# A two-layer graph network: fewer gathers in the prologue, one load for 103 rows of dst, and a transposition moved from the first to the second layer

**Trace summary.** How to read it: one execution, slowest core, us unless ns; L and a number is a source line. 1 busy time by engine, 2 the same in 40 slices (tenths; PEclk the granted TensorE clock), 3 DMA queues, 4 the chain that set the end, 5 groups by cost and what they waited for, 6 DMA issues and landing times.

```text
span 2179.5 us, 38681 instructions
## 1 busy us (share of the span) xinstructions
PE 1546.4 (71%) x10412; PEld 1373.2 (63%) x10412; DVE 1333.6 (61%) x5925; ACT 130.0 (6%) x322; POOL 1592.2 (73%) x1672
## 2 busy tenths in 40 slices
PE   1877777877788678678756777767677677776764
PEld 1766666666667566566546666666666666665764
DVE  2855665656656665666336566676666566666666
ACT  3000000000000000000010000000000000000000
POOL 5777777777777777777377777777777777777772
PEclk9877877778867896886768888888888888888887
DMA  3444443444444444444255555555555555555551
GB/s 97 141 115 109 130 122 111 130 113 111 131 112 118 124 121 117 116 121 113 63 137 144 148 146 145 146 145 147 146 146 147 144 149 145 142 148 146 148 140 51
DMA packets 190065, 279.26 MB, mean 128 GB/s; under 512 B 78083, under 2 KB 123290, under 8 KB 190027
## 3 DMA queue, kind: packets, MB, share of 16 engines
q0 software_dynamic: 66560, 163.68, 28.0%
q1 hardware_dynamic: 103774, 100.66, 16.0%
q10 hardware_dynamic: 19693, 14.48, 2.3%
HBM read 263.98 MB, written 14.69 MB: 128 GB/s over the span
## 4 chain that ended last, share of the span: by engine, by line
POOL 45%; PE 21%; issue 18%; DMA 10%; DVE 2%; POOLq 0%; SPq 0%; ACT 0%; DVEq 0%; ACTq 0%
POOL ring L205 28%; POOL ring L804 18%; PE ps L894 8%; DMA ring<-table,src_slot 7%; PE ps L896 4%; PE ps_agg L692 4%; PE ps_agg L907 3%; DMA ring<-in_x_dram,src_slot 2%; DMA x_blk<-in_x_dram 1%; DVE S L861 0%; PE ps L471 0%; DMA src_slot<-in_src_dram 0%; PE ps L473 0%; PE ps L392 0%; PE ps L393 0%
## 5 line engine op out<-in xcount | busy, mean ns | idle before, releaser
L804 POOL DMA_INDIRECT ring<-table,src_slot x832 | 798.4, 960 | 285.4 <-issue 245.5
L205 POOL DMA_INDIRECT ring<-in_x_dram,src_slot x832 | 792.8, 953 | 266.5 <-issue 250.8
L692 PE MATMUL ps_agg<-S,ring 128*128 128x128 f32 x3328 | 528.3, 329 | 248.2 <-DMA ring<-in_x_dram,src_slot 211.9
L894 PE MATMUL ps<-ring,ident 128*128 128x128 f32 x1664 | 485.0, 383 | 292.9 <-DMA ring<-table,src_slot 274.1
L692 PEld LDWEIGHTS ps_agg<-S,ring 128*128 128x128 f32 x3328 | 496.9, 239 | 286.8 <-DMA ring<-in_x_dram,src_slot 229.2
L894 PEld LDWEIGHTS ps<-ring,ident 128*128 128x128 f32 x1664 | 346.2, 258 | 310.6 <-issue 216.7
L573 DVE SCALAR_TENSOR_TENSOR act_out<-ps,bcast 128x128 f32<-128x128 f32 x832 | 190.1, 286 | 258.7 <-PE ps L896 258.5
L896 PE MATMUL ps<-q_win,ST 128*128 128x128 bf16 x2496 | 347.9, 262 | 0.0
L896 PEld LDWEIGHTS ps<-q_win,ST 128*128 128x128 bf16 x2496 | 269.5, 122 | 28.7
L861 DVE TENSOR_SCALAR S<-iota_w,rel,weight 128x128 f32<-128x128 f32 x832 | 223.0, 362 | 6.4 <-ACT weight L579 5.0
L907 PE MATMUL ps_agg<-S,ring 128*128 128x128 f32 x1664 | 209.4, 280 | 3.5 <-DVE S L861 3.5
(11 more groups left out here) (113 smaller groups left out, 1057.0 us busy)
## 6 DMA issues: line engine op xcount, KB each, us to landing
ring<-in_edge_attr_dram SPq DMA_DIRECT2D x103, 512.0 KB, 3.5
rel_bc<-rel_rows SPq DMA_DIRECT2D x104, 256.0 KB, 3.5
ring<-in_x_dram,src_slot POOLq DMA_INDIRECT x832
ring<-table,src_slot POOLq DMA_INDIRECT x832
q_win<-q_parts SPq DMA_DIRECT2D x104, 96.0 KB, 2.2
table<-tab_blk ACTq DMA_DIRECT2D x26, 242.0 KB
q_parts<-q_blk ACTq DMA_DIRECT2D x26, 181.5 KB
src_slot<-in_src_dram SPq DMA_DIRECT2D x206, 4.0 KB
```

Source lines behind the costliest of these rows:

```text
L205: nc.gpsimd.indirect_dma_start(out=ring[:, u, j * D:(j + 1) * D], out_offset=None, in_=x, in_offset=bass.IndirectOffsetOnAxis(ap=src_slot[ ...
L692: last = nc.tensor.matmul(ps_agg[u % 2][:, at:at + W], ring[:, u, lhs_at + j * D:lhs_at + (j + 1) * D], S[:, u, j, :], start=j == 0, stop= ...
L804: nc.gpsimd.indirect_dma_start(out=ring[:, u, 2 * j * D:2 * (j + 1) * D], out_offset=None, in_=table, in_offset=bass.IndirectOffsetOnAxis( ...
L894: nc.tensor.matmul(cols, ident[:, :], ring[:, u, (2 * j + 1) * D:(2 * j + 2) * D], start=True, stop=False)
```

**Old kernel.**

| what | value |
| --- | --- |
| time, median of 3 executions | 2185.76 us (2181.37 to 2186.88) |
| the profiled execution: its time, its span | 2181.37 us, 2179.5 us |
| GpSimd (POOL) busy | 1592.2 us (73%) |
| TensorE (PE) busy | 1546.4 us (71%) |
| VectorE (DVE) busy | 1333.6 us (61%) |
| ScalarE (ACT) busy | 130.0 us (6%) |
| DMA, mean over the span | 128 GB/s |
| granted TensorE clock, mean | 0.81 |

**Task.**

```python
def _L0_gnn_ref(nfeats, efeats, src, dst, W_msg_w, W_msg_b, W_app_w, W_app_b):
    msg_in = jnp.concatenate([nfeats[src], efeats], axis=-1)
    msg = msg_in @ W_msg_w.T + W_msg_b
    msg_sum = jax.ops.segment_sum(msg, dst, num_segments=N_NODES)
    deg = jax.ops.segment_sum(jnp.ones((msg.shape[0],), msg.dtype), dst, num_segments=N_NODES)
    h_neigh = jnp.where(deg[:, None] > 0, msg_sum / jnp.maximum(deg, 1.0)[:, None], jnp.zeros_like(msg_sum))
    apply_in = jnp.concatenate([nfeats, h_neigh], axis=-1)
    return jax.nn.relu(apply_in @ W_app_w.T + W_app_b)

def _L1_gnn_ref(x, edge_index, W1, b1, W2, b2, gamma, beta):
    src = edge_index[0]
    tgt = edge_index[1]
    edge_feat = jnp.concatenate([x[src], x[tgt]], axis=1)
    h = jax.nn.relu(edge_feat @ W1 + b1)
    w = jax.nn.sigmoid(h @ W2 + b2)[:, 0]
    agg = jax.ops.segment_sum(w[:, None] * x[src], tgt, num_segments=x.shape[0])
    attended = x + agg
    ...
    return out
edge_index = jnp.stack([src, dst])
x = _layernorm(x + _L0_gnn_ref(x, edge_attr_128, src, dst, L0_gnn_W_msg_w, L0_gnn_W_msg_b, L0_gnn_W_app_w, L0_gnn_W_app_b), axis=-1)
x = _layernorm(x + _L1_gnn_ref(x, edge_index, L1_gnn_W1, L1_gnn_b1, L1_gnn_W2, L1_gnn_b2, L1_gnn_gamma, L1_gnn_beta), axis=-1)
```

**Change tried.** Six edits. The prologue issues two groups of gathers instead of four. The 103 full rows of `dst` come in one load instead of two of 96 and 7 rows. `acc_x` is cleared by a VectorE memset and `acc_e` and `acc_deg` are copied from it, instead of three copies of a zero column. The subtraction that makes `rel_nat` no longer permutes (p j) to (j p); the comparison that makes `ST` does it instead, by a strided write, once for each group of the second layer. Between the layers `acc_x` is cleared by VectorE behind its first `ST`, not by ScalarE. The tile `zero` goes.

```diff
--- before.py
+++ after.py
@@ -38,7 +38,7 @@
 REST_P, REST_J = REST // TILES, REST % TILES
 SLOTS = 4
 TURNS = G // SLOTS
-EARLY = 4
+EARLY = 2
 PEELED = 3
 W = 128
 PAIRS = TURNS
@@ -135,7 +135,6 @@
         base_i = sb("base_i", [1, G], I32)
         ok_i = sb("ok_i", [1, 1], I32)
         no_node = sb("no_node", [P, TILES], I32)
-        zero = sb("zero", [P, 1])
 
         src_slot = sb("src_slot", [P, SLOTS, TILES], I32)
         dst_slot = sb("dst_slot", [P, SLOTS, TILES], I32)
@@ -215,8 +214,7 @@
                 for u in range(SLOTS):
                     sp.dma_start(src_slot[:, u, :], src_g[u]).then_inc(src_in0[u], DMA)
                 sp.wait_ge(memset_ok, 1)
-                for lo, hi in ((0, 96), (96, FULL)):
-                    sp.dma_start(dst_nat[lo:hi, :], dst[lo * GE:hi * GE].rearrange("(g e) -> g e", e=GE)).then_inc(ld_dst, DMA)
+                sp.dma_start(dst_nat[0:FULL, :], dst[0:FULL * GE].rearrange("(g e) -> g e", e=GE)).then_inc(ld_dst, DMA)
                 sp.dma_start(dst_nat[FULL:G, 0:REST], dst[FULL * GE:E].rearrange("(g e) -> g e", g=1)).then_inc(ld_dst, DMA)
                 sp.dma_start(wmsg_sb[:, :], w_msg).then_inc(ld_par, DMA)
                 sp.dma_start(wapp_sb[:, :], w_app).then_inc(ld_par, DMA)
@@ -246,10 +244,10 @@
 
             @block.vector
             def _(dve):
-                nc.vector.memset(zero[:, :], 0.0).then_inc(acc_zero, 1)
                 nc.vector.memset(dst_nat[:, :], N - 1).then_inc(memset_ok, 1)
                 nc.vector.memset(ones[:, :], 1.0).then_inc(memset_ok, 1)
                 nc.vector.memset(no_node[:, :], NO_NODE)
+                nc.vector.memset(acc_x[:, :], 0.0).then_inc(acc_zero, 1)
                 dve.wait_ge(iota_ok, 2)
                 nc.vector.tensor_copy(iota_w[:, :], iota_i[:, :])
                 nc.vector.tensor_copy(iota_p[:, :], iota_pi[:, :])
@@ -257,7 +255,7 @@
                 nc.vector.tensor_scalar(floor_i[:, :], iota_pi[0:G, :], 1, None, ALU.arith_shift_right).then_inc(memset_ok, 1)
                 dve.wait_ge(memset_ok, 3)
                 nc.vector.tensor_scalar(floor[:, :], floor_i[:, :], float(BN), float(-BN), ALU.mult, ALU.add)
-                dve.wait_ge(ld_dst, 3 * DMA)
+                dve.wait_ge(ld_dst, 2 * DMA)
                 nc.vector.tensor_copy(dst_f[:, :], dst_nat[:, :]).then_inc(dve_pro, 1)
                 dve.wait_ge(dve_pro, 1)
                 nc.vector.tensor_reduce(low[:, :], dst_f[:, :], AX_X, ALU.min)
@@ -265,9 +263,7 @@
                 dve.wait_ge(dve_pro, 2)
                 nc.vector.tensor_scalar(base[:, :], low[:, :], float(BASE_MAX), None, ALU.min).then_inc(dve_pro, 1)
                 dve.wait_ge(dve_pro, 3)
-                nc.vector.tensor_scalar(rel_nat[:, :].rearrange("g (j p) -> g j p", j=TILES),
-                                        dst_f[:, :].rearrange("g (p j) -> g j p", j=TILES),
-                                        base[:, 0:1], None, ALU.subtract).then_inc(dve_pro, 1)
+                nc.vector.tensor_scalar(rel_nat[:, :], dst_f[:, :], base[:, 0:1], None, ALU.subtract).then_inc(dve_pro, 1)
                 nc.vector.tensor_scalar(base_l[:, :], ones[0:G, :], base[:, 0:1], None, ALU.mult)
                 nc.vector.tensor_tensor(spread[:, :], high[:, :], base[:, :], ALU.subtract)
                 nc.vector.tensor_tensor(fits[:, 1:2], low[:, :], floor[:, :], ALU.is_ge).then_inc(dve_pro, 1)
@@ -298,8 +294,8 @@
             @block.scalar
             def _(act):
                 act.wait_ge(acc_zero, 1)
-                for acc, n in ((acc_x, D), (acc_e, D), (acc_deg, 1)):
-                    nc.scalar.copy(acc[:, :], zero[0:n, 0:1].to_broadcast([n, WINDOWS * W]))
+                nc.scalar.copy(acc_e[:, :], acc_x[:, :])
+                nc.scalar.copy(acc_deg[:, :], acc_x[0:1, :])
                 act.wait_ge(pe_pro, 1)
                 nc.scalar.copy(wT[:, :, :].rearrange("p a b -> p (a b)"), ps4[0][:, :])
                 nc.scalar.copy(bcast[:, 0:3, :].rearrange("p a b -> p (a b)"), ps4[1][:, 0:3 * D])
@@ -750,8 +746,6 @@
                 act_store0(act, PAIRS - 2)
                 for phase in (act_products0, act_turn0, act_store0):
                     phase(act, PAIRS - 1)
-                act.wait_ge(cut, PAIRS)
-                nc.scalar.copy(acc_x[:, :], zero[:, 0:1].to_broadcast([P, WINDOWS * W])).then_inc(cleared, 1)
 
             def sp_layer1(sp):
                 def load_window(i, u):
@@ -830,7 +824,8 @@
                     dve.wait_ge(row_in[u], DMA * (i + 1))
                     if there(i - 1):
                         dve.wait_ge(h_done, 2 * (g - SLOTS + 1))
-                    nc.vector.tensor_scalar(ST[:, u, :, :].rearrange("w j p -> w (j p)"), rel_bc[:, u, :],
+                    nc.vector.tensor_scalar(ST[:, u, :, :].rearrange("w j p -> w p j"),
+                                            rel_bc[:, u, :].rearrange("w (p j) -> w p j", j=TILES),
                                             iota_p[:, 0:1], None, ALU.is_equal).then_inc(st_ready, 1)
 
                 def step(i, u):
@@ -863,6 +858,8 @@
                     last.then_inc(sw_ready, 1)
 
                 one_hots(0, 0)
+                dve.wait_ge(cut, PAIRS)
+                nc.vector.memset(acc_x[:, :], 0.0).then_inc(cleared, 1)
                 dve.wait_ge(cleared, 1)
                 for n in range(PEELED * SLOTS):
                     step(*divmod(n, SLOTS))
```

**Estimate beforehand.** The prediction took GpSimd's issue of gathers, at a pitch of 1.25 us, to bound the kernel. Its terms were 2186 us plus 3 for the start, less a little, 0 for the rest: 2188 us, 8 in 10 between 2175 and 2208.

**Effect.** The kernel now needs 8.1% more time.

The changed kernel takes 2358.28 us (median of 4 executions, 2354.4 to 2362.8), the kernel before 2183.57 us (2181.15 to 2186.88): about 175 us slower. Three further executions of the changed kernel took 2356.85 to 2364.14 us; the ratio of the means over all seven is 1.0805, 95% interval 1.0783 to 1.0828.

The account below looks back on a forecast made before the run.

Parts of the forecast that it names:

- What bounds the layer: Both layers: GpSimd bounds the kernel, each layer issuing 832 gathers at 0.94 us plus 0.30 us, a pitch of 1.25 us.
- VectorE has room, so a longer ST costs 0: Second layer: 70 to 170 us more of VectorE work costs 0, since VectorE idles 258.5 us before L573 alone.
- slow side: Gathers: longer VectorE writes could stretch them, taking the whole time up to 2215 us; slower had chance 0.33.
- The length of ST: Second layer: the strided ST write takes 0.7 to 1.6 us more, 104 times, 70 to 170 us of VectorE.
- The load of 103 rows: Prologue: dst in one piece goes through one DMA engine (8 in 10), takes 23 us and lands near 27.
- The start as a whole: Prologue and first layer: GpSimd resumes near 39 us and reaches gather 33 near 59, plus 3 us.
- the 9 us forecast for a start without the slow load: Prologue: if nothing else holds it, GpSimd resumes at 27.1 us, a gain of about 9 us; whole time 2177 us.
- Clearing acc_x between the layers: Between the layers: clearing acc_x stays beside the gathers and costs 0.
- The chances: Whole kernel: 8 in 10 between 2175 and 2208 us; faster 0.22, same 0.45, slower 0.33.

**Why the prediction was wrong.**

**The main cause.** The change turned the making of the one-hot matrix ST, once for each of the 104 groups of the second layer, from a row-wise VectorE write of 0.485 us into a strided one of 2.51 us. GpSimd issues the gathers and sets the pace of that layer. A gather that began less than 0.6 us ahead of such a write, or up to 0.62 us into it, did not finish while the write ran: 74 of them ended 0.10 to 0.14 us after it, 28 ended 0.27 to 0.36 us after it. So 832 gathers took 979.0 us and not 798.4. These 180.6 us are the slowdown: the profiled span grew from 2179.5 to 2362.9 us, by 183.4. With the transposition alone put back into the prologue, all other edits kept, the kernel took 2181.89 us against 2184.37 before, and the gathers 798.3 us.

The Trainium skill, page "SBUF — State Buffer", section "Who interferes with whom", says that a `tensor_scalar` in a mode that uses both VectorE ports holds the pair it shares with GpSimd for the whole instruction, that GpSimd fully blocks meanwhile, and that `tensor_reduce` never contends on trn2. The traces agree: gathers were held by `tensor_scalar` ST writes of 1.13 and 2.51 us, and with 257.5 us of added reductions their mean stayed at 956 ns. In one thing they differ: by that section whoever issues first gets the pair and the other waits, but here gathers that had begun up to 0.59 us ahead of the write were held too. The same page, section "A bandwidth-pool intuition that's wrong (but worth ruling out)", has the blocked work end about 115 ns after VectorE's instruction; here it was 0.10 to 0.14 us for 74 of the 102 held gathers, and 0.3 us for the other 28. That the strided write keeps the shared pair is inferred from these times; the trace has no record of a port.

**What bounds the layer: right.** The prediction said that GpSimd's pitch of 1.25 us a gather paces both layers. It does, and that is why all of the lengthening reached the end.

**VectorE has room, so a longer ST costs 0: the step that failed.** The room was real: reductions of 257.5 us added to the second layer of the kernel before left the time at 2179.8 us against 2184.4. But room on VectorE was the wrong account. A strided write of the same kind and length into a tile that nobody reads, added to the kernel before while ST stayed short, gave 2351.43 us. The price of the instruction was charged to the engine that runs it, while the engine that sets the pace paid. The prediction named stretched gathers as its slow side, but sized them at some 30 us in all (2215 us at most) and gave the range no room for more. The trace of the kernel before had shown the hold already. A gather beside the permuted subtraction of the prologue (10.03 to 11.19 us) took 1.66 us instead of 0.94, and in the second layer 27 gathers of over 1.05 us lay beside a row-wise ST write; the one shown here ends 0.12 us behind it:

```profile
10.35 1.66 POOL L205 DMA_INDIRECT ring<-in_x_dram,src_slot  x1 [0.30 <-issue]
...
1528.97 1.09 POOL L804 DMA_INDIRECT ring<-table,src_slot  x1 [0.30 <-issue]
1529.46 0.48 DVE L833 TENSOR_SCALAR ST<-rel_bc,iota_p 128x1024 bf16<-128x1024 bf16 x1
```

**The length of ST: mis-sized.** Forecast was 0.7 to 1.6 us more, from a subtraction with permuted reads that took 1.16 us. Measured was 2.0 us more. Reading permuted (16 bytes apart) and writing in a row took 1.13 us, close to that subtraction; writing 256 bytes apart took 2.51 us. The forecast priced a strided write by a strided read. With ST at 1.13 us the whole kernel took 2240.05 us, also outside the range.

**The load of 103 rows: right.** It was forecast to go through one DMA engine, take some 23 us and land near 27; dst was there 20 us after the issue, at 22.8 us, against 4 us after it before, and with pieces of 96 and 7 rows VectorE didn't wait for it. The Trainium skill, page "DMA: Bandwidth & Descriptors", section "Why a DMA increments its semaphore by 16 and not by 1", gives 103 rows to one engine by its rule; the traces agree in the time, without naming the engine.

**The start as a whole: nearly nothing, as forecast, but not for all the reasons given.** Forecast was plus 3 us, with GpSimd back at work near 39 us and at gather 33 near 59. It was back at 34.2 us and at gather 33 at 54.6, which is 1.2 us earlier than before (55.8), and the last gather of the first layer starts 0.3 us later than before. Not foreseen was the first gather at 7.2 us instead of 1.1. It took back about 6 us even with dst loaded in two pieces, so that the 9 us forecast for a start without the slow load did not come in full: in that kernel GpSimd was back at 33.1 us and not near 27, and the whole took 2178.62 us, 0.2% under the kernel before (interval of the ratio 0.9962 to 0.9998).

**Clearing acc_x between the layers: 0, as forecast.** The memset took 5.39 us, gathers beside it 0.95 us.

**The chances.** The 8 in 10 for 2175 to 2208 us and the 0.55 for faster or slower together fit only if times inside that range already count as faster or slower.

**What to carry to other kernels.**

Where GpSimd issues the gathers and paces a stage, price a VectorE instruction twice: by its own length and by what it does to the gather beside it. Look in the timeline for a gather that ends just behind a VectorE instruction; here the row-wise write of 0.485 us cost the gathers some 7 us in all, while the same write made strided cost nearly its full added length in each group, although VectorE was idle a third of the time. A transposition done once ahead of the loop (1.16 us) is cheaper than 104 times inside it, and on the read side it is cheaper than on the write side.

**What the runs showed of the hardware.**

- A VectorE `tensor_scalar` of 1024 bf16 elements on 128 partitions took 0.485 us in a row, 1.13 us with reads 16 bytes apart and 2.51 us with writes 256 bytes apart.
- Of the gathers that an ST write held up, most ended 0.10 to 0.14 us after it, with the 231 of all three lengths of ST taken together. The others ended 0.27 to 0.36 us after it with the strided write (2.51 us) and 0.79 to 0.86 us after it with the two others (0.485 and 1.13 us). Beside a `tensor_reduce` of 1.89 us a gather took 0.95 us.
- A load of 103 rows of 4 KB landed in 20 us, the same rows as 96 and 7 in 4 us.
- The first gather took 7.2 us beside a memset of 5.39 us, while later gathers beside the same memset took 0.95 us. Why is open; it was not tried.
